# Graph layer on one core: TensorE's rows and picks ahead of the second product, the node layer norm inside the edge loop, the weighted one-hot in two VectorE passes

**Profiler page.** How to read it: one execution, slowest core, us unless ns; L and a number is a source line. 1 busy time by engine, 2 the same in 40 slices (tenths; PEclk the granted TensorE clock), 3 DMA queues, 4 the chain that set the end, 5 groups by cost and what they waited for, 6 DMA issues and landing times.

```text
span 1077.2 us, 23264 instructions
## 1 busy us (share of the span) xinstructions
PE 822.9 (76%) x5574; PEld 656.8 (61%) x5674; DVE 933.7 (87%) x2819; ACT 758.4 (70%) x3843; POOL 747.9 (69%) x810
## 2 busy tenths in 40 slices
PE   4657788888887777777777778777777777777776
PEld 4545666666666566666666666656666566665565
DVE  3655999999999888988988988889899898898885
ACT  2435888778777777777777777777777777677665
POOL 2177777777777777777777777777777777777710
PEclk9777999999999999999999999999999999999998
DMA  7665333333333233333323333323333333332204
GB/s 189 184 203 131 88 91 87 89 87 90 87 88 87 80 85 90 81 85 88 86 81 86 90 78 87 88 79 87 88 81 85 89 86 80 86 90 78 55 11 120
DMA packets 96611, 100.10 MB, mean 93 GB/s; under 512 B 43470, under 2 KB 71627, under 8 KB 96536
## 3 DMA queue, kind: packets, MB, share of 16 engines
q0 software_dynamic: 25120, 51.50, 18.9%
q1 hardware_dynamic: 71392, 47.92, 15.9%
q10 hardware_dynamic: 72, 0.40, 0.2%
HBM read 88.12 MB, written 11.63 MB: 93 GB/s over the span
## 4 chain that ended last, share of the span: by engine, by line
POOL 68%; issue 22%; SPq 2%; PE 2%; DVE 2%; ACT 1%; DMA 1%; POOLq 0%; ACTq 0%; DVEq 0%
POOL a_src L518 68%; SPq L392 1%; SPq L402 1%; DMA src_table<-tab_src 1%; ACT junk L324 1%; DVE ps_t L364 0%; ACT x_all L680 0%; PE ps_c L843 0%; DMA out<-x_all 0%; PE ps_h L714 0%; DMA a_src<-src_table,src_idx 0%; DVE seg L1034 0%; PE ps_c L714 0%; DVE stf L1089 0%; SPq L394 0%
## 5 line engine op out<-in xcount | busy, mean ns | idle before, releaser
L518 POOL DMA_INDIRECT a_src<-src_table,src_idx x782 | 741.0, 948 | 278.5 <-issue 278.5
L324 ACT ACTIVATE junk<-ps_c 128x128 bf16<-128x128 f32 x784 | 206.4, 278 | 236.1 <-PE ps_c L795 233.4
L341 PE MATMUL ps_c<-a_src,ident 128*128 128x512 f32 x392 | 215.2, 631 | 119.6 <-DMA a_src<-src_table,src_idx 112.3
L364 DVE SCALAR_TENSOR_TENSOR ps_t<-ps_h,rstd,beta_bc 128x128 f32<-128x128 f32 x784 | 221.0, 350 | 0.1
L1034 DVE TENSOR_SCALAR seg<-ps_t,dst_rel,ew_all 128x64 f32<-128x64 f32 x784 | 214.3, 337 | 0.0
L351 PEld LDWEIGHTS ps_h<-mid,z 128*128 128x128 f32 x1568 | 208.4, 194 | 7.6
L351 PE MATMUL ps_h<-mid,z 128*128 128x128 f32 x1568 | 208.9, 277 | 5.1
L324 ACT ACTIVATE junk<-ps_h 128x128 bf16<-128x128 f32 x784 | 211.6, 317 | 0.0
L807 PE MATMUL ps_o<-seg,y 128*128 128x64 f32 x1568 | 208.2, 276 | 4.0 <-DVE y L369 4.0
L324 ACT ACTIVATION_READ_ACCUMULATOR junk<-ps_h 128x1 f32 x784 | 195.2, 250 | 0.0
L807 PEld LDWEIGHTS ps_o<-seg,y 128*128 128x128 f32 x1568 | 191.4, 192 | 4.4 <-DVE y L369 4.3
(11 more groups left out here) (143 smaller groups left out, 526.0 us busy)
## 6 DMA issues: line engine op xcount, KB each, us to landing
dst_bc<-dst_dram SPq DMA_DIRECT2D x98, 252.0 KB
a_src<-src_table,src_idx POOLq DMA_INDIRECT x782
win<-dst_table SPq DMA_DIRECT2D x196, 31.5 KB
dst_table<-tab_dst SPq DMA_DIRECT2D x12, 384.0 KB, 3.0
src_table<-tab_src SPq DMA_DIRECT2D x12, 256.0 KB, 3.3
out<-x_all SPq DMA_DIRECT2D x12, 256.0 KB, 2.3
x_all<-in_x SPq DMA_DIRECT2D x3, 768.0 KB, 11.2
x_all<-in_x SPq DMA_DIRECT2D x1, 512.0 KB, 8.6
```

What stands on the lines that cost most here:

```text
L324: ins = nc.scalar.activation(junk[:, which, junk_buf, t, :], bank[:, t, :], ACT.Square, accum_out=sums[:, t:t + 1])
L341: nc.tensor.matmul(bank[:], ident[:], a_src[:, slot, :, :], start=True, stop=True)
L364: ins = nc.vector.scalar_tensor_tensor(ps_u[:, t, :], bank[:, t, :], rstds[:, t:t + 1], beta2_bc[:], op0=ALU.mult, op1=ALU.add)
L518: nc.gpsimd.indirect_dma_start(out=dest, out_offset=None, in_=table, in_offset=bass.IndirectOffsetOnAxis(ap=index, axis=0)).then_inc(done, 16)
```

**Starting point.**

| | before |
|---|---|
| time, median of 3 runs | 1081.5 us (1081.3 to 1082.03) |
| the profiled execution's own time | 1079.05 us |
| its span, first to last instruction | 1077.2 us |
| GpSimd busy | 747.9 us, 69% |
| VectorE busy | 933.7 us, 87% |
| TensorE busy | 822.9 us, 76% |
| ScalarE busy | 758.4 us, 70% |
| chain that ended last | POOL 68%, issue 22%, the rest 10% |
| mean granted TensorE clock | 0.972 |

**Computes.**

```python
def layer_norm(h, g, b):
    m = jnp.mean(h, axis=-1, keepdims=True)
    v = jnp.mean((h - m) ** 2, axis=-1, keepdims=True)
    return (h - m) * jax.lax.rsqrt(v + EPS) * g + b
source, target = (edge_index[0], edge_index[1])
ef = jnp.concatenate([x[source], x[target]], axis=1)
h = jax.nn.leaky_relu(layer_norm(ef @ w1 + b1, g1, be1), SLOPE)
h = jax.nn.leaky_relu(layer_norm(h @ w2 + b2, g2, be2), SLOPE)
h = h * edge_attr[:, None]
out = jax.ops.segment_sum(h, target, num_segments=N)
...
x = _layernorm(x + _L0_gnn_ref(...), axis=-1)
```

**Change tried.** On TensorE a step did turn, second product, rows and picks, segment sums; it now does turn, rows and picks, second product, segment sums. The scaled and shifted second norm is written back into its own `ps_h` bank in place of a shared bank in `ps_t[0]`; the second product therefore waits until the activation has read the bank (`y_ready`). The weighted one-hot of a group was four VectorE ops, one for each tile, comparing and weighting; it is now a comparison over all four tiles into PSUM at the beginning of the step and a multiplication by the weights into SBUF at the old place. From round 2 to round 24 (R) each round copies two finished node tiles out of `acc` (step 2), centres them (step 3), takes statistics (steps 4 and 5), root (6), reciprocal and scaling (7), and ScalarE issues their store. 46 of 49 tiles are done so; three remain for after the last sum. The rounds 0 to 2 are written out and the hardware loop runs over 3 to 23. A fourth condition joins those under which the fast path is taken. The slow path (not taken with these inputs) is given the old code for the node norm.

```diff
--- before.py
+++ after.py
@@ -131,7 +131,8 @@
         dst_s = sb("dst_s", [S, J, GE], I32)
         dst_min = sb("dst_min", [S, J], F32)
         dst_max = sb("dst_max", [S, J], F32)
-        miss = sb("miss", [S, 3, J], F32)
+        miss = sb("miss", [S, 4, J], F32)
+        first_col = sb("first_col", [S, 1], F32)
         base_col = sb("base_col", [S, 1], F32)
         base_diag = sb("base_diag", [S, S + 1 + G], F32)
         base_bc = sb("base_bc", [P, S], F32)
@@ -171,6 +172,9 @@
         seg_wide = x_all[:, 4 * NB:4 * NB + 4 * T, :].rearrange("p (t n) c -> p t (n c)", n=4)
 
 
+        held = sb("held", [P, 2, P], F32)
+        fin2 = sb("fin2", [P, 2, C], F32)
+        fin3 = sb("fin3", [P, NN - 2 * (R - 1), C], F32)
         stf = sb("stf", [P, 2, 4, 6], F32)
         mvf = sb("mvf", [P, 2, 4, 2], F32)
         stdf = sb("stdf", [P, 2, 4], F32)
@@ -185,8 +189,10 @@
         ps_t = [psum(f"ps_t{b}", [P, 512]) for b in range(2)]
 
         wide_banks = ps_c + ps_h
-        ps_u = ps_t[0][:].rearrange("p (t c) -> p t c", t=T)
+        ps_l = ps_t[0][:].rearrange("p (t c) -> p t c", t=T)
+        ps_f = ps_t[0][:, 0:2 * C].rearrange("p (t c) -> p t c", t=2)
         iota_ps = ps_t[1][:, 0:W]
+        hot_ps = ps_t[1][:, W:W + T * W].rearrange("p (t w) -> p t w", t=T)
 
 
         w1_in = sem("w1_in")
@@ -264,6 +270,8 @@
 
 
         sums_done = sem("sums_done")
+        node_held = sem("node_held")
+        out2_done = sem("out2_done")
         fT_ready = sem("fT_ready")
         stf_ready = sem("stf_ready")
         mvf_ready = sem("mvf_ready")
@@ -289,6 +297,12 @@
                 self.turn = turns[(k - lag) // K]
 
         LAST = (G + 6) // K
+        LATE = 2 * (R - 1)
+        assert 0 < NN - LATE <= 4 and R > 4
+
+        def pair(r):
+
+            return not isinstance(r, int) or 2 <= r <= R
 
         def tiles(g):
 
@@ -299,8 +313,9 @@
 
             B = K // J
             ahead = range(-B, B)
-            step(0, {q: q + 1 for q in ahead}, {0: 1, -1: 0})
-            with eng.Fori(1, R) as r:
+            for r in range(3):
+                step(r, {q: r * B + q + 1 for q in ahead}, {0: r + 1, -1: r})
+            with eng.Fori(3, R) as r:
                 step(r, {q: eng.snap(r * B + (q + 1)) for q in ahead}, {0: eng.snap(r + 1), -1: r})
             for r in range(R, LAST + 1):
                 step(r, {q: r * B + q + 1 for q in ahead}, {0: r + 1, -1: r})
@@ -334,8 +349,8 @@
             return nc.scalar.activation(aff[:, b, :], ps_cT[:], ACT.Identity, bias=be1_high[:, 0:1],
                                         scale=g1_col[:, 0:1])
 
-        def act_low2():
-            return nc.scalar.activation(u_low[:], ps_u, ACT.Copy, scale=SLOPE)
+        def act_low2(bank):
+            return nc.scalar.activation(u_low[:], bank[:], ACT.Copy, scale=SLOPE)
 
         def pe_source_rows(bank, slot):
             nc.tensor.matmul(bank[:], ident[:], a_src[:, slot, :, :], start=True, stop=True)
@@ -361,12 +376,12 @@
 
         def dve_scale_shift2(bank, rstds):
             for t in range(T):
-                ins = nc.vector.scalar_tensor_tensor(ps_u[:, t, :], bank[:, t, :], rstds[:, t:t + 1], beta2_bc[:],
+                ins = nc.vector.scalar_tensor_tensor(bank[:, t, :], bank[:, t, :], rstds[:, t:t + 1], beta2_bc[:],
                                                      op0=ALU.mult, op1=ALU.add)
             return ins
 
-        def dve_leaky2(slot):
-            return nc.vector.tensor_tensor(y[:, slot, :, :], ps_u, u_low[:], ALU.max)
+        def dve_leaky2(slot, bank):
+            return nc.vector.tensor_tensor(y[:, slot, :, :], bank[:], u_low[:], ALU.max)
 
         def dve_accumulate(part, sums):
             return nc.vector.scalar_tensor_tensor(part, sums, size2_col[:, 0:1], part, op0=ALU.mult, op1=ALU.add)
...
+            def fast():
+                rounds(sp, step)
+                full = NN - LATE if NL == P else NN - LATE - 1
+                sp.wait_ge(fin_ready, R)
+                sp.dma_start(out[LATE * P:(LATE + full) * P].rearrange("(t p) c -> p t c", p=P),
+                             fin3[:, 0:full, :]).then_inc(out_done[0], 16)
+                if NL < P:
+                    sp.dma_start(out[(NN - 1) * P:N], fin3[0:NL, full, :]).then_inc(out_done[0], 16)
+                sp.wait_ge(out_done[0], 16 * (1 + (NL < P)))
+
+            both_paths(sp, fast, general)
...
@@ -643,7 +669,29 @@
                         act_sum_squares(0, g.buf, ps_c[g.buf], ssq[:, 1 - b, 0, :]).then_inc(ssq1_ready[g.place], 1)
                     if norm2:
                         act.wait_ge(u_ready[g5.place], g5.count)
-                        act_low2().then_inc(low_ready[g5.place], 1)
+                        act_low2(ps_h[g5.buf]).then_inc(low_ready[g5.place], 1)
+                    if k == 2 and pair(r):
+
+                        act.wait_ge(acc_done, r * 2)
+                        if not isinstance(r, int) or r > 2:
+                            act.wait_ge(fT_ready, r - 2)
+                        nc.scalar.copy(held[:].rearrange("p j c -> p (j c)"),
+                                       acc[:, bass.ds(r * (2 * P) + (MARGIN - 4 * P), 2 * P)]).then_inc(node_held, 1)
+                    if k == 6 and pair(r):
+                        act.wait_ge(mvf_ready, r - 1)
+                        nc.scalar.activation(stdf[:, 0, 0:2], mvf[:, 0, 0:2, 1], ACT.Sqrt,
+                                             bias=eps_col[:, 0:1]).then_inc(stdf_ready, 1)
+                    if k == 7 and pair(r):
+                        act.wait_ge(rstdf_ready, r - 1)
+                        if not isinstance(r, int) or r > 2:
+                            act.wait_ge(out2_done, (r - 2) * 16)
+                        for j in range(2):
+                            ins = nc.scalar.activation(fin2[:, j, :], ps_f[:, j, :], ACT.Copy,
+                                                       scale=rstdf[:, 0, j:j + 1])
+                        ins.then_inc(fin_ready, 1)
+                        act.wait_ge(fin_ready, r - 1)
+                        act.dma_start(out[bass.ds(r * (2 * P) - 4 * P, 2 * P)].rearrange("(t p) c -> p t c", p=P),
+                                      fin2[:]).then_inc(out2_done, 16)
 
             def general():
                 with act.Fori(0, G) as g:
...
+            def fast():
+                rounds(act, step)
+                late = NN - LATE
+                act.wait_ge(mvf_ready, R)
+                nc.scalar.activation(stdf[:, 0, 0:late], mvf[:, 0, 0:late, 1], ACT.Sqrt,
+                                     bias=eps_col[:, 0:1]).then_inc(stdf_ready, 1)
+                act.wait_ge(rstdf_ready, R)
+                for j in range(late):
+                    ins = nc.scalar.activation(fin3[:, j, :], ps_l[:, j, :], ACT.Copy, scale=rstdf[:, 0, j:j + 1])
+                ins.then_inc(fin_ready, 1)
+                act.wait_ge(out2_done, 16 * (R - 1))
+
+            both_paths(act, fast, general)
...
@@ -774,13 +834,6 @@
                             g4 = Back(counts, turns, k, 4)
                             pe.wait_ge(z_ready[g4.place], g4.count)
                         pe_turn(g.buf).then_inc(cT_ready[g.place], 1)
-                    if live(r, k, 4):
-                        g = Back(counts, turns, k, 4)
-                        if live(r, k, 6):
-                            g6 = Back(counts, turns, k, 6)
-                            pe.wait_ge(u_ready[g6.place], g6.count)
-                        pe.wait_ge(z_ready[g.place], g.count)
-                        pe_second_product(g.buf, ps_h[g.buf]).then_inc(h_ready[g.place], 1)
                     if live(r, k, 1):
                         g = Back(counts, turns, k, 1)
                         if live(r, k, 3):
@@ -795,6 +848,13 @@
                             mm = nc.tensor.matmul(ps_c[g.buf][:, t, :], pick[:, g.buf, t * P:(t + 1) * P],
                                                   win[:, g.slot, :], start=False, stop=True, skip_group_check=True)
                         mm.then_inc(c_ready[g.place], 1)
+                    if live(r, k, 4):
+                        g = Back(counts, turns, k, 4)
+                        if live(r, k, 6):
+                            g6 = Back(counts, turns, k, 6)
+                            pe.wait_ge(y_ready[g6.place], g6.count)
+                        pe.wait_ge(z_ready[g.place], g.count)
+                        pe_second_product(g.buf, ps_h[g.buf]).then_inc(h_ready[g.place], 1)
                     if live(r, k, 6):
 
                         g = Back(counts, turns, k, 6)
@@ -808,6 +868,22 @@
                                                   start=(g.place == 0 and t == 0), stop=True, skip_group_check=True)
                         if g.place == J - 1:
                             mm.then_inc(o_ready, 1)
+                    if k == 3 and pair(r):
+                        pe.wait_ge(node_held, r - 1)
+                        if not isinstance(r, int) or r > 2:
```

(134 more changed lines are left out.)

**Forecast.** GpSimd's gathers were taken to pace the edge loop at 4.98 us a group, leaving it unchanged. The end saves 15.2 us and the drain gives back 1, so 14.2 us less: 1067 us, range 1060 to 1073.

**Outcome.** Change in run time: -1.5%.

The changed kernel took 1064.76 us, median of four runs (1064.65 to 1065.29), against 1081.4 us (1080.03 to 1082.03) of the kernel before. The ratio is 0.985, 95% interval 0.9838 to 0.9862: 1.5% faster, 16.6 us by the medians. The profiled execution has a span of 1063.5 us, against 1077.2 us; these two lie only 13.7 us apart, as the execution of the kernel before that was profiled took 1079.05 us, 2.4 less than its median, and that of the changed kernel 1065.29, 0.5 more than its own.

The account below looks back on a forecast made before the run.

Parts of the forecast that it names:

- GpSimd's gathers pace the loop, so the rest is worth nothing there: Edge loop: four gathers take 4.98 us; other engines' changes are worth nothing while each stays under that; loop unchanged.
- The end saves 15.2 us: After the last sum: 46 of 49 node tiles move into the loop, three remain, 9.7 us to the end; saves 15.2 us.
- I give back 1 us in the drain: Drain: the last pair's work and its ScalarE-issued store fall where ScalarE and VectorE alternate; costs 1 us.
- my sum of 14.2: Whole kernel: 14.2 us less, from 15.2 us saved at the end and 1 us given back in the drain.
- The one-hot gets 0.25 us a group lighter: VectorE in the loop: four ops at 1.09 us a group become two passes of 0.42 us each, 0.25 us less.
- my estimate: Node norm in the loop, per eight groups: about 1.0 us on VectorE and, with the copies, 1.6 us on ScalarE.
- The step that failed: Edge loop: busy VectorE 4.45, ScalarE 3.61, TensorE 3.91 us a group; changes cost nothing while each stays under 4.98 us.
- a ring of waits might close at 5.1 us a group: Loop rival: new order puts product behind gather's arrival; chain at 5.1 us gives back 24 us, 1091 us; slower 0.06.
- my fear: Loop rival: TensorE's new order closes a chain at more than 4.98 us a group; 1091 us at 5.1; slower 0.06.
- my number: Whole kernel: forecast time of 1067 us, range 1060 to 1073, faster 0.91.

**Why the prediction was right, and where it was right by luck.**

**The main cause is the node norm's place.** With everything else of the change kept and only the node norm put back behind the loop, the kernel took 1078.5 us against 1080.2 us of the kernel before (ratio 0.9982); with the whole change it takes 1064.8 us against 1081.4 (0.985). Of the 16.6 us, about 14 come from normalising 46 of 49 node tiles inside the edge loop, where the gathers leave the other engines time, and not one after another behind the last sum.

**"GpSimd's gathers pace the loop, so the rest is worth nothing there": right.** 241 gathers began in 300 us before and after, 4.98 us for a group of four. With one of four gathers left out the kernel before fell from 1080 to 1013 us (one run). The busy shares alone mislead: VectorE was busy 87% of the span and GpSimd 69%, as 0.30 us between two gathers count as idle. The Trainium skill, Perfetto Trace Analysis, section "Identifying the Most-Contended Engine", takes the engine with the highest occupancy as the one to work on; here the measurement says otherwise. The section "Optimization Strategy" of the same page says of kernels with several regimes that "performance may be improved by interleaving those regimes"; this case bears it out, with the 14 us above.

**"The end saves 15.2 us": right in kind, 1.5 us too small.** From the last sum's start to the end it took 25.3 us before and 8.6 us after, 16.7 less. Products (1.65 us for 1.6), statistics (1.0) and the last store (3.5 us from its issue to the end for 3.7) came as put; root, reciprocal and hand-overs took 0.7 us for 1.1, the scaling 0.9 for 1.1, the two store issues 0.5 from one to the next for 1.2 in all.

**"I give back 1 us in the drain", from the last gather to the last sum: mis-sized, and something else came on top.** The drain grew by 0.2 us net, the sum of two parts that I hadn't separated: with the node norm behind the loop the changed order and one-hot shorten it to 24.2 us, and the last pair's work brings it back to 26.0. But the last gather starts 2.8 us later in the profile: it is behind by 0.9 us at the first gather, 1.8 at the fifth and 1.4 at the 200th, and the rest is a drift over the 580 gathers after that, about 2.4 ns each. The kernel with the node norm behind the loop drifts alike (by 1.7 us over the same gathers). Single profiles don't settle where that comes from: the kernel before varies from 1078.4 to 1082.6 us from run to run. So by the profiles 16.7 us less 3.0 give 13.7, close to my sum of 14.2 because two terms were too small, the saving by 1.5 us and what is given back by 2. That the medians show 16.6 us lies in the 2.4 us by which the profiled execution of the kernel before was under its median, and 0.5 in that of the changed kernel.

**"The one-hot gets 0.25 us a group lighter": right, and hardly worth anything.** The two passes take 432 and 410 ns for 1.09 us of the four ops. With the four ops put back the changed kernel took 1068.2 us against 1081.8 (0.9875), an interval that touches that of the whole change. The node norm adds to a round of eight groups 0.9 us on VectorE for the 1.0 of my estimate, and 1.4 on ScalarE for 1.6; what the estimate left out is the 0.97 us a round in which ScalarE works on nothing behind its scaling.

**The step that failed is the test itself: busy time under 4.98 us a group.** I took each engine's busy time, 4.45 us for VectorE, as the measure of the room in the loop, and named the new order on TensorE as the danger: with the second product behind the rows a ring of waits might close at 5.1 us a group and the kernel take 1091 us. With the new order TensorE did wait longer for gathered rows (172.8 us for 112.3), and that cost nothing. The runs showed the reverse of my fear. The change frees `ps_t[0]` for the node norm by leaving the second norm in its own bank; that bank is then needed until the activation has read it, and the next second product but one waits for that. In the old order this closes a ring of waits, one that returns to where it began, over two groups: VectorE's step up to the activation, second product, rows, picks, ScalarE's sums of squares, `u_low`, sums of squares and std, and VectorE's step again, 10.2 us or 5.1 us a group. The kernel before with this one edit took 1120.7 us for 1081.8, while VectorE was busy 88% of the loop (265.48 us of 300), no more than before (267.86). With the node norm added in that order it took 1185.1 us, 104.9 us slower than the kernel before, since in a loop without slack each of the 23 pairs costs 3.5 us.

The new order puts rows and picks ahead of the second product, so they no longer stand behind the activation, and the ring opens: there the 23 pairs cost 2.2 us in all by the profiles, 3.6 by the medians. Put directly: with the node norm in the loop and the four-op one-hot, the old order took 1185.1 us and the new one 1068.2. The new order was not the risk of the change but its condition, and my number was right by luck, only because the change contained it.

**What the hidden work costs.** With one of four gathers left out, so that the gathers no longer pace the loop, the changed kernel took 1011.8 us and the kernel before 1012.6 (one run each): the 17 us saved at the end are spent in the loop. So the gain of this change holds as long as the gathers are the pace.

**What to carry to other kernels.**

Room in a software-pipelined loop is not the gap between an engine's busy time and the period; follow the ring of waits that a reused buffer closes, and add up its latencies. Work that depends on finished parts of a loop's result belongs into the loop when another engine paces it, but look for the step that it stretches and for the slots that win it back. When a change consists of several edits, ask for each whether the gain comes from it or only goes through it: here order, bank and lighter one-hot together bring 1.8 us, while with the node norm in the loop the old order costs 117 us more than the new one.

**What the runs showed of the hardware.**

In the kernel with the old order and the node norm in the loop, TensorE's clock fell in the loop. Its busy time by stretch, granted clock third from the end, and the second product of two steps of its timeline:

```profile
639.00:642.00 3.00, 0.59 (x6) 0.48 (x6) 2.98 (x9) 3.00 (x18) 2.39 (x3) 1.00 0.30 77
642.00:643.20 1.20, 0.43 (x4) 0.19 (x2) 1.20 (x5) 1.11 (x3) 0.90 (x2) 0.82 0.30 79
643.20:646.00 2.80, 2.68 (x10) 2.36 (x11) 2.80 (x10) 0.05 (x1) 0.27 (x1) 0.50 0.31 100
646.00:650.00 4.00, 2.66 (x21) 2.05 (x21) 1.59 (x5) 2.81 (x18) 2.06 (x3) 0.98 0.08 27
...
636.36 1.05 PE L366 MATMUL ps_h<-mid,z 128*128 128x128 f32 x8 [1.18 <-DVE y L384]
...
643.72 1.91 PE L366 MATMUL ps_h<-mid,z 128*128 128x128 f32 x8
```

TensorE was busy 0.59 of 3.0 us while it waited for VectorE's `z`, late behind ScalarE's store; then it was granted 0.50, the lower of its two levels (1.2 GHz), and the second product took 1.91 us for 1.05. Such a stretched hand-over is paid twice: VectorE's reciprocals, one a step, are in most rounds of this kernel 6.9 to 7.4 us apart twice, at the step behind the store and again two steps later. The Trainium skill, TensorE: Matmul & The Clock Gate, section "Why this matters for your kernels", advises against long idle gaps between bursts of matmuls, since the half clock comes back behind them; the trace agrees, with 0.50 granted behind that stretch. In the changed kernel the mean granted clock from 700 to 1000 us is 0.99.

In the changed kernel ScalarE stores what its own activations have just made. Behind the 0.62 us of these it did no other work for 0.97 us, the issue of the store (0.38 us) included; so it was in most of the 23 rounds.
